# Mixture-of-experts tiles: up products with the weights as the stationary operand, copied to a fixed place per tile

## The diff under test

U and V of the main tiles are formed transposed: the weight block of 128 hidden units is the stationary operand and the 128 transposed rows are the moving one, so hid comes out with the hidden units on the partitions, as the down product wants it. The transposes of hid, their bank and ScalarE's copy go. The stationary operand is read from a fixed place: SyncE copies the tile's W1 and W2 (512 KB each) from the resident weights to one of two buffers of `w_up`. U has a semaphore of its own, so the sigmoid no longer waits for V. The early tiles are as they were.

```diff
-        hidT = sb("hidT", [P, 2, H])
+        w_up = sb("w_up", [P, 2, 2, KC, H])
...
+            def bring_up_weights(j, par, first=False):
+
+                e = sp.value_load(expert[0:1, j:j + 1], min_val=0, max_val=E - 1)
+                for half, (w_sb, near, used) in enumerate(((w1_sb, w1_near, u_full), (w2_sb, w2_near, uv_full))):
+                    if not first:
+                        sp.wait_ge(used, j - 1)
+                    sp.dma_start(w_up[:, par, half, :, :].rearrange("p k h -> p (k h)"),
+                                 w_sb[:, bass.ds(e * (KC * H), KC * H)]).then_inc(near[par], 16)
+
+            sp.wait_ge(expert_made, 1)
+            sp.wait_ge(w_exp, 16 * 3 * E)
+            bring_up_weights(0, 0, first=True)
+            bring_up_weights(1, 1, first=True)
+            for j in range(2, TILES):
+                bring_up_weights(j, j % 2)
             sp.wait_ge(scattered, 16 * (EARLY + TILES))
...
             def sigmoid(j, par):
-                act.wait_ge(uv_full, j + 1)
+                act.wait_ge(u_full, j + 1)
                 act.activation(sig[:, par, :], ps_U[par][:, :], ACT.Sigmoid).then_inc(sig_made, 1)
-
-            def copy_hidden(j, par):
-                act.wait_ge(h_full, j + 1)
-                act.activation(hidT[:, par, :], ps_H[:, :], ACT.Copy).then_inc(h_out, 1)
...
                 dve.wait_ge(u_used, j + 1)
+                dve.wait_ge(uv_full, j + 1)
                 dve.tensor_tensor(hid[:, par, :], ps_V[par][:, :], hid[:, par, :], ALU.mult).then_inc(hid_made, 1)
...
-            def up(j, par, e, half):
-
-                w, dst = ((w1_sb, ps_U), (w2_sb, ps_V))[half]
+            def up(j, par, half, turn):
+
+                near, dst = ((w1_near, ps_U), (w2_near, ps_V))[half]
                 if half == 0:
                     pe.wait_ge(hid_made, j + 1)
                     pe.wait_ge(x_out, FREE_X + j + 1)
-                for k in range(KC):
-                    ins = pe.matmul(dst[par][:, :], rowsT[:, par, k * P:(k + 1) * P],
-                                    w[:, bass.ds(e * (KC * H) + k * H, H)], start=k == 0, stop=k == KC - 1)
-                if half == 1:
-                    ins.then_inc(uv_full, 1)
-
-            def hidden_in(j, par):
-                pe.wait_ge(h_out, j + 1)
+                pe.wait_ge(near[par], turn)
+                for c in range(HC):
+                    for k in range(KC):
+                        ins = pe.matmul(dst[par][:, c * P:(c + 1) * P], w_up[:, par, half, k, c * P:(c + 1) * P],
+                                        rowsT[:, par, k * P:(k + 1) * P], start=k == 0, stop=k == KC - 1)
+                ins.then_inc((u_full, uv_full)[half], 1)
+
+            def down(j, par, e):
+                pe.wait_ge(y_made, j + 1)
                 pe.wait_ge(hid_made, FREE_UV + j + 1)
                 for k in range(HC):
-                    ins = pe.transpose(ps_H[:, k * P:(k + 1) * P], hid[:, par, k * P:(k + 1) * P], ident[:, :])
-                ins.then_inc(h_full, 1)
-
-            def down(j, par, e):
-                pe.wait_ge(y_made, j + 1)
-                pe.wait_ge(h_out, FREE_H + j + 1)
-                for k in range(HC):
-                    ins = pe.matmul(ps_Y[par][:, 0:D], hidT[:, par, k * P:(k + 1) * P],
+                    ins = pe.matmul(ps_Y[par][:, 0:D], hid[:, par, k * P:(k + 1) * P],
                                     w3_sb[:, bass.ds(e * (HC * D) + k * D, D)], start=k == 0, stop=k == HC - 1)
                 ins.then_inc(y_full, 1)
```

More of the change, by code:

```diff
@@ L233, in flamingo_moe @@
         ps_U, ps_V = bank[0:2], bank[2:4]
-        ps_X, ps_H, ps_Y = bank[5], bank[4], bank[6:8]
+        ps_X, ps_Y = bank[5], bank[6:8]
         def halves(ap):
@@ L289, in flamingo_moe @@
         x_full, x_out = sem("x_full"), sem("x_out")
-        uv_full, sig_made, u_used, hid_made = sem("uv_full"), sem("sig_made"), sem("u_used"), sem("hid_made")
-        h_full, h_out = sem("h_full"), sem("h_out")
+        w1_near, w2_near = ([sem(f"{name}{i}") for i in range(2)] for name in ("w1_near", "w2_near"))
+        u_full, uv_full, sig_made, u_used, hid_made = sem("u_full"), sem("uv_full"), sem("sig_made"), sem("u_used"), sem("hid_made")
         y_full, y_made, y_free = sem("y_full"), sem("y_made"), sem("y_free")
@@ L297, in flamingo_moe @@
         FREE_A, FREE_S, FREE_PROBS, FREE_T, FREE_PROBST, FREE_O, FREE_L = QT, 2, NSM, 1, 2, 1, 1
-        FREE_ROWS, FREE_X, FREE_UV, FREE_H, FREE_Y, FREE_YB = RB, 1, 2, 1, 2, 1
+        FREE_ROWS, FREE_X, FREE_UV, FREE_Y, FREE_YB = RB, 1, 2, 2, 1
         CONSTS_ATTN, CONSTS = 5, 17
@@ L720, in _ @@
             act.sem_inc(x_out, FREE_X)
-            act.sem_inc(h_out, FREE_H)
             copy_rows(0, 0)
@@ L730, in _ @@
                     copy_rows(j + 2, par)
-                    copy_hidden(j, par)
                     sigmoid(j + 1, 1 - par)
@@ L734, in _ @@
                 copy_rows(j + 2, j % 2)
-                copy_hidden(j, j % 2)
                 sigmoid(j + 1, (j + 1) % 2)
-            second, last = TILES - 2, TILES - 1
-            copy_hidden(second, second % 2)
+            last = TILES - 1
             sigmoid(last, last % 2)
-            copy_hidden(last, last % 2)
         @block.vector
@@ L1517, in _ @@
             rows_in(0, 0, 0)
-            up(0, 0, tile_expert(0), 0)
+            up(0, 0, 0, 16)
             hidden_in_early(4)
             rows_in(1, 1, 0)
-            up(0, 0, tile_expert(0), 1)
+            up(0, 0, 1, 16)
             down_early(4)
@@ L1525, in _ @@
                     j = RB * i + u
-                    e_up, e_down = tile_expert(j + 1), tile_expert(j)
-                    up(j + 1, 1 - u % 2, e_up, 0)
+                    e_down = tile_expert(j)
+                    up(j + 1, 1 - u % 2, 0, 16 * (2 * i + (u + 1) // 2 + 1))
                     rows_in(j + 2, (u + 2) % RB, i + (u + 2) // RB)
-                    hidden_in(j, u % 2)
-                    up(j + 1, 1 - u % 2, e_up, 1)
+                    up(j + 1, 1 - u % 2, 1, 16 * (2 * i + (u + 1) // 2 + 1))
                     down(j, u % 2, e_down)
             for j in range(LOOPED, TILES - 1):
-                e_up, e_down = tile_expert(j + 1), tile_expert(j)
-                up(j + 1, (j + 1) % 2, e_up, 0)
+                e_down = tile_expert(j)
+                up(j + 1, (j + 1) % 2, 0, 16 * ((j + 1) // 2 + 1))
                 if j + 2 < TILES:
                     rows_in(j + 2, (j + 2) % RB, (j + 2) // RB)
-                hidden_in(j, j % 2)
-                up(j + 1, (j + 1) % 2, e_up, 1)
+                up(j + 1, (j + 1) % 2, 1, 16 * ((j + 1) // 2 + 1))
                 down(j, j % 2, e_down)
             last = TILES - 1
-            hidden_in(last, last % 2)
             down(last, last % 2, tile_expert(last))
```

## What the kernel has to compute

```python
x = x + tanh(g_xattn) * attention(layernorm(x), ctx, ctx, mask, Wq, Wk, Wv)
logits = einsum('bsd,de->bse', layernorm(x), Wg)
top_vals, top_idx = top_k(logits, 2); probs = softmax(top_vals)
for e in range(8):
    u = h @ W1[e]; v = h @ W2[e]              # h = layernorm(x), 256 -> 512
    out += ((u * sigmoid(u) * v) @ W3[e]) * weights[..., e]
x = x + tanh(g_ffn) * out
```

## The kernel as it stood

| what | value |
|---|---|
| time, median of 3 | 486.31 us (486.14 to 486.97) |
| profiled execution: its time, and its span | 485.92 us, 484.1 us |
| granted TensorE clock, mean | 0.987 |
| TensorE busy (page, part 1) | 454.8 us, 94% |
| VectorE / ScalarE / GpSimd busy | 280.1 / 238.5 / 154.3 us |
| U and V products (L1496), busy | 128.7 us, 272 instructions |
| down products (L1512), busy | 64.4 us, 272 instructions |
| hidden transposes (L1505), busy | 20.4 us, 136 instructions |
| 256 KB transfer from SBUF to SBUF (k_stack), issue to landing | 2.5 us |
| gather / scatter of one main tile, issue to landing | 2.8 / 3.8 us |

### Profiler output for the unedited kernel

How to read it: one execution, slowest core, us unless ns; L and a number is a source line. 1 busy time by engine, 2 the same in 40 slices (tenths; PEclk the granted TensorE clock), 3 DMA queues, 4 the chain that set the end, 5 groups by cost and what they waited for, 6 DMA issues and landing times.

```text
span 484.1 us, 9215 instructions
## 1 busy us (share of the span) xinstructions
PE 454.8 (94%) x2692; PEld 308.0 (64%) x2693; DVE 280.1 (58%) x973; ACT 238.5 (49%) x529; POOL 154.3 (32%) x160
## 2 busy tenths in 40 slices
PE   6999999999999889998889899999999999999981
PEld 5766777777777667675458565656666666666651
DVE  5488989899988979987695122222222333333220
ACT  2488887878877768977221222222222222222220
POOL 4210212121311202633223344444444444444331
PEclk9999999999999989999999999999999999999997
DMA  5957564737375353601121222232322222223221
GB/s 180 314 181 200 187 213 170 230 141 236 123 209 191 126 168 136 215 23 58 63 22 25 42 44 45 43 45 44 49 45 46 45 50 43 44 43 43 33 23 22
DMA packets 36596, 50.40 MB, mean 104 GB/s; under 512 B 3921, under 2 KB 22993, under 8 KB 36561
## 3 DMA queue, kind: packets, MB, share of 16 engines
q1 hardware_dynamic: 29024, 39.60, 25.2%
q0 software_dynamic: 7536, 10.36, 13.7%
HBM read 23.73 MB, written 9.44 MB: 69 GB/s over the span
## 4 chain that ended last, share of the span: by engine, by line
PE 56%; DVE 3%; issue 2%; ACT 1%; DMA 1%; POOLq 0%; POOL 0%; DVEq 0%; ACTq 0%
PE bank L1496 25%; PE bank L1512 11%; PE bank L1505 3%; PE bank L1249 3%; PE bank L1353 3%; PE bank L1365 2%; PE bank L1263 2%; PE bank L1486 2%; PE bank L1464 1%; PE bank L1236 1%; PE bank L1179 1%; DMA out_rows<-y,scatter_row 1%; PE bank L1321 1%; DVE probs L803 1%; PE bank L1298 1%
## 5 line engine op out<-in xcount | busy, mean ns | idle before, releaser
L1496 PE MATMUL bank<-w_sb,rowsT 128*128 x272 | 128.7, 595 | 1.4 <-ACT rowsT L718 0.7
L608 ACT ACTIVATE probs<-probs,neg_max 128x256 f32<-128x256 f32 x256 | 114.1, 503 | 11.7 <-DVE neg_max L803 11.1
L1132 DVE TENSOR_TENSOR hid<-bank,sig 128x512 f32<-128x512 f32 x34 | 23.5, 691 | 142.5 <-ACT sig L710 142.5
L803 DVE CUSTOM_DVE_ANT_0 probs<-bank,penalty 128x256 f32<-128x256 f32 x256 | 95.9, 418 | 11.2 <-PE bank L1236 6.0
L552 POOL DMA_INDIRECT out_rows<-y,scatter_row x34 | 53.5, 1575 | 105.4 <-DVE y L1139 102.4
L1249 PE MATMUL bank<-ident,probs 128*128 128x128 f32 x512 | 79.8, 281 | 0.0
L1496 PEld LDWEIGHTS bank<-w_sb,rowsT 128*128 128x128 f32 x272 | 48.4, 190 | 38.2 <-issue 36.9
L1249 PEld LDWEIGHTS bank<-ident,probs 128*128 128x128 f32 x512 | 60.2, 144 | 16.9 <-issue 9.9
L1512 PEld LDWEIGHTS bank<-w_sb,hidT 128*128 128x128 f32 x272 | 51.6, 190 | 22.2 <-issue 16.9
L1512 PE MATMUL bank<-w_sb,hidT 128*128 x272 | 64.4, 379 | 0.9 <-ACT hidT L714 0.9
L718 ACT ACTIVATE rowsT<-bank 128x256 f32<-128x256 f32 x34 | 13.0, 383 | 99.2 <-PE bank L1486 99.2
(11 more groups left out here) (198 smaller groups left out, 544.5 us busy)
## 6 DMA issues: line engine op xcount, KB each, us to landing
w_sb<-in_L_ffn_W SPq DMA_DIRECT2D x24, 512.0 KB, 6.4
k_stack<-k_parts SPq DMA_DIRECT2D x32, 256.0 KB, 2.5
q_stack<-q_parts SPq DMA_DIRECT2D x32, 256.0 KB, 2.5
c_in<-in_ctx SPq DMA_DIRECT2D x8, 256.0 KB, 6.1
x_in<-in_x SPq DMA_DIRECT2D x8, 256.0 KB, 3.0
out_rows<-x_res SPq DMA_DIRECT2D x8, 256.0 KB, 2.2
xn_rows<-xn_b SPq DMA_DIRECT2D x8, 256.0 KB, 2.1
mask_in<-in_mask_BxS_ik SPq DMA_DIRECT2D x8, 128.0 KB, 4.1
```

What stands on the lines that cost most here:

```text
L608: ins = act.activation(probs[:, n % NSM, t, :], probs[:, n % NSM, t, :], ACT.Exp, bias=neg_max[:, n % NSM, t:t + 1], scale=-1.0)
L803: ins = dve.tensor_tensor_reduce(out=probs[:, n % NSM, t, :], in0=score_bank(b_par, n)[:, t * S:(t + 1) * S], in1=penalty[b_par][:, t, :], ...
L1132: dve.tensor_tensor(hid[:, par, :], ps_U[par][:, :], sig[:, par, :], ALU.mult).then_inc(u_used, 1)
L1496: ins = pe.matmul(dst[par][:, :], rowsT[:, par, k * P:(k + 1) * P], w[:, bass.ds(e * (KC * H) + k * H, H)], start=k == 0, stop=k == KC - 1)
```

## Forecast, written ahead of the run

TensorE was taken to bound the main tiles: 0.44 us saved less 0.19 us added gives 0.25 us per tile, 8.5 us over 34 tiles, 486.3 to about 477.8; less 1 us of gain, 479 us predicted, range 476 to 490 us.

## Timing with the edit

The edit saved 2.4% of the run time.

The changed kernel takes 473.69 us (median of 4, 472.88 to 476.39) against 486.23 us (median of 4, 485.35 to 486.97) in the same runs: a ratio of 0.9755, 95% interval 0.9728 to 0.9782. The profiled execution took 472.88 us, with a span of 471.1 us.

What follows compares the result with a forecast made beforehand.

Steps and rivals of the forecast that it cites:

- TensorE sets the tile, the transposes are worth 0.44 us, ScalarE's copy is off the path: Main tiles: TensorE issues without a gap, 5.82 us a tile; removing four hidden-row transposes saves 0.44 us, ScalarE's copy nothing.
- Narrow products go at the pace of their weight loads, 0.19 us a tile dearer: Turned up products: 32 per tile at 0.113 us each take 3.63 us where the wide ones took 3.44 us.
- The sum, 0.25 us times 34, less 1 us: Whole kernel: 0.25 us less per tile, 8.5 us over 34 tiles, minus 1 us for later scatters and seams.
- The transfers fit: DMA engines in main tiles: 3.1 us for added transfers plus 1.65 us for gathers and scatters, 4.8 of 5.6 us.
- The strongest rival: Main tiles: scatters sharing engines with whole 512 KB transfers chain at 6.1 us per tile, about 496 us; slower overall: chance 0.22.
- The start costs nothing: Before the main tiles: the first two transfers are issued well before their products, so no time is added.
- The tail gains nothing: End of the kernel: no gain, because the last scatter waits for the one before it, not for TensorE.

## Afterwards

### Why the prediction was right in its direction and too small in its size

**Main cause, shown.** The kernel is 12.5 us faster (486.23 to 473.69 us) mainly because the four transposes of the hidden rows left TensorE, which sets every main tile. With the transposes and ScalarE's copy of their result left out alone, a tile went from 5.82 to 5.38 us and the kernel took 469.8 us. Making the up products narrow gives 0.14 us of a tile back: 5.52 us in the changed kernel. Over 31 tiles, from the first down products to those of tile 31, the trace shows 182.40 us before, 166.81 us without transposes, and 171.07 us with the change. Of the 15.6 us between the first two, 0.44 us a tile makes 13.6, and 2.0 are a stall of TensorE in six of the tiles, which also went.

**TensorE sets the tile, the transposes are worth 0.44 us, ScalarE's copy is off the path.** Right for TensorE and for the transposes: 5.82 - 5.38 = 0.44 us. Of the copy it is right in the usual tile only. Six tiles, one in each round of TensorE's loop, had a stall that the forecast did not see, and it went when the copy went together with the transposes.

**Narrow products go at the pace of their weight loads, 0.19 us a tile dearer.** The size came out at 0.14 us. The forecast's pace of 0.113 us is the duration of the 64 products that build the gather table, 68 columns each, divided by 64; a duration includes a modelled end that overlaps the next group, while the wide products were read from start to start. Read that way the table products took 262.44 - 255.34 = 7.10 us, 0.111 us each, which makes the tile only 0.11 us dearer. The up products, with 128 columns, ran at 0.112 us (1.79 us for 16). The router's products, with 8 columns, ran at 0.101 us (237.25 - 236.44 = 0.81 us for eight). Three groups' starts in the kernel before:

```profile
236.44 0.95 PE L1298 MATMUL bank<-wg_sb,xT 128*128 128x8 f32 x8
237.25 1.10 PE L1353 MATMUL bank<-w_sb,area 128*128 x2
...
262.44 1.93 PE L1353 MATMUL bank<-w_sb,area 128*128 x4
```

From 8 to 128 columns the pace hardly moves, so the columns do not set it, which agrees with the forecast; whether it is the load itself or another cost of each instruction is not shown. The wide products cost 1.72 us for four, so a quarter of one is 0.108 us, and the narrow form is dearer by only 0.004 us each, 32 times a tile. The Trainium skill, page "TensorE: Matmul & The Clock Gate", section "LDWEIGHTS (loading the stationary operand)", gives a load's time in ns as its columns divided by 1.2; for 128 columns that makes an estimate of 107 ns. The start-to-start distance here, 112 ns, lies a little above it.

**The sum, 0.25 us times 34, less 1 us.** This is the step that failed, in three terms.

- The largest is that one usual tile, in which TensorE "issues without a gap", was taken for all. The kernel before had six tiles of the 31 at 6.11 to 6.23 us, where TensorE's loop of four tiles begins a new round. The excess was 182.40 - 31 x 5.818 = 2.0 us, and the change removed it: all tiles up to tile 31 last 5.51 or 5.52 us in the changed kernel.
- The gain of a tile was 0.30 us instead of 0.25, because the narrow products cost 0.14 us more and not 0.19: 1.6 us over 31 tiles.
- 1 us was taken off for late scatters and seams. With all but the first two tiles' transfers left out the kernel took 474.3 us, no less than with them, so late scatters cost nothing.

Together these are 4.6 us of the 5.3 us between 479 and 473.69. The profiled execution was a further 0.84 us ahead by chance before the main tiles began, and smaller terms of both signs, at the start and at the end, nearly cancel.

What makes the long tiles is shown only in part. With only the fixed place and its transfers taken over (constant addresses, but transposes and copy kept) the 31 tiles took 180.3 us and the kernel 484.6 us; with only transposes and copy left out (register addresses kept) the long tiles were gone as well. A second such stall stood at the loop's entry: from the last early tile's down products to those of tile 0 it took 6.31 us before and 5.52 us after, 0.49 us more than the usual tile's gain. It went with the constant addresses, and stayed (0.52 us) with only the main tiles' transposes and copy left out; there the early tile's transposes and copy still stand ahead. Where unlooped code follows the last round, the tile took 5.82 us (439.38 to 445.20), without a stall. A reading that fits all this, argued and not shown: the wait for the copy keeps TensorE's instruction stream less than 1 us ahead of its products (the copy ends at 296.78, the down products start at 297.70), and the register work at the head of the next round then no longer fits into the 1.73 us of down products. Neither the wait alone nor the length of the lead was varied, so the cause of the stall stays open.

**The transfers fit.** Right: forecast 4.8 of 5.6 us of the DMA engines, 0.86; measured 0.78. The two 512 KB transfers take 0.513 x 5.52 = 2.8 us of a tile, not 3.1, and land in 3.3 us. The 474.3 us without the transfers of 32 tiles, 33.6 MB, say that they are free here.

**The strongest rival, a chain of scatters that sets the tile at 6.1 us and 496 us.** It did not happen. The scatters did land later, 4.7 us after their issue instead of 3.8, because the transfers share the engines with them: without the transfers it is 3.8 us again. But before 27 of 29 scatters from 280 to 440 us GpSimd still waited for VectorE's result, 2.6 us each (3.0 us before the change), so 0.9 us more could be hidden. The margin is thin. The other two scatters waited for the one before them, and one of them came 437.66 - 431.37 = 6.29 us after it, as long as the rival's tile of 6.1 us:

```profile
431.37 1.58 POOL L568 DMA_INDIRECT out_rows<-y,scatter_row  x1 [2.58 <-DVE y L1147]
433.25 1.01 POOL L558 DMA_INDIRECT rows<-xn_rows,gather_row  x1 [0.30 <-issue]
437.66 1.58 POOL L568 DMA_INDIRECT out_rows<-y,scatter_row  x1 [3.40 <-DMA out_rows<-y,scatter_row]
```

TensorE's tiles stayed at 5.51 or 5.52 us through it. The mistake was to price every scatter as if it waited for a whole transfer. The Trainium skill, page "DMA: Bandwidth & Descriptors", section "Issuing engines are not separate DMA queues", says that transfers issued by different engines end up on the same 16 DMA engines and interleave; the median delay of 0.9 us, against 1.6 us for a transfer in full, agrees.

**The start costs nothing.** Half right. From the table products to the down products of tile 0 the time is the same (24.91 and 24.88 us), but only because two things cancel: 0.8 us was gained at tile 0 (0.30 us of the tile and 0.49 us of the stall), and 0.7 us was lost in an early tile's down products soon after the first transfers were issued; the last section has the lines.

**The tail gains nothing.** Nearly right. TensorE finished its last tile sooner, and the last scatter then still waited for the one before it, 2.72 us on the DMA. The 0.80 us gained after tile 31's down products are 0.30 us of one more tile, 0.16 us in the second-last result (down products to result 2.16 us before, 2.00 after), and 0.35 us in the distance of the last two scatters, 4.62 us before and 4.27 us after. That distance was 4.45 us with the fixed place alone, 4.34 us with the transposes alone left out, and 4.43 us with only the first transfers, so the last part may be variation between executions.

### What to carry to other kernels

If a transpose only serves to bring the output of one product into the layout that the next one wants, turn the first product round: in fp32 a product of 128 columns per weight load was dearer than its share of a 512-column one by only 4%, while a 128x128 transpose cost 0.110 us, as much as one instruction of such a narrow product. Before pricing a tile, look at the starts of all tiles: the difference between the mean (5.88 us) and the usual tile (5.82 us) over 31 tiles was a sixth of the whole gain. The idle time of the busy engine does not show it.

### What the runs showed of the hardware

- TensorE's stall at the head of a loop round, 0.3 to 0.4 us, went to zero, not to half, with each of two different changes: the up products' weights at constant addresses, or the hidden transposes and the copy left out.
- fp32 products with a full 128x128 weight load each came 0.101 us apart with 8 columns, 0.111 us with 68 and 0.112 us with 128; those with 512 columns came 0.43 us apart.
- Transfers of 1 MB a tile from SBUF to SBUF, a DMA share of 0.78 in place of 0.29, did not change the busy time of TensorE's weight loads (154.02 us of 160) by a hundredth of a microsecond, nor the tile of 5.52 us.
- In all three kernels that issue the first four transfers at about 260 us, the next down products, those of an early tile, came 0.7 us late. Timeline of the changed kernel:

```profile
263.81 1.88 PE L1361 MATMUL bank<-w_sb,area 128*128 x4
266.26 1.99 PE L1373 MATMUL bank<-w_sb,area 128*128 x8 [0.57 <-issue]
```

  266.26 - 263.81 = 2.45 us, where the kernel before and the one without transposes show 1.72 us (264.64 to 266.36, and 264.88 to 266.60), and the two others with transfers show 2.41 and 2.42 us. The idle time is marked "issue" again, and no instructions were fetched over the DMA queues between 258 and 264 us in any of the five. The delay stands in all three kernels with the transfers and in neither without; these three also share the constant addresses, so that the transfers cause it is not shown. Later transfers came with no such delay.
